# A mixture of four experts summed in two steps on two engines, and several side steps moved by one to four slots

**Trace summary.** How to read it: one execution, slowest core, us unless ns; L and a number is a source line. 1 busy time by engine, 2 the same in 40 slices (tenths; PEclk the granted TensorE clock), 3 DMA queues, 4 the chain that set the end, 5 groups by cost and what they waited for, 6 DMA issues and landing times.

```text
span 1463.3 us, 32157 instructions
## 1 busy us (share of the span) xinstructions
PE 1329.3 (91%) x12106; PEld 788.0 (54%) x12170; DVE 1204.2 (82%) x2378; ACT 928.3 (63%) x2028; POOL 742.8 (51%) x964
## 2 busy tenths in 40 slices
PE   5998589999999999999999999999999999999781
PEld 3887335555555555555555555555555555555341
DVE  6775698788989898989899898989898989888334
ACT  2454137766766767767676767676776766766761
POOL 4453223355555646464646555656555555634541
PEclk8999799999999999999999999999999999999995
DMA  6200661503333333333333324141423333330000
GB/s 237 98 34 9 71 74 20 65 9 45 44 39 50 40 49 40 50 39 50 40 50 38 51 28 57 17 58 19 59 30 45 45 39 50 40 49 3 7 6 5
DMA packets 59633, 65.83 MB, mean 45 GB/s; under 512 B 20312, under 2 KB 58200, under 8 KB 58456
## 3 DMA queue, kind: packets, MB, share of 16 engines
q1 hardware_dynamic: 59048, 62.59, 29.1%
q10 hardware_dynamic: 432, 1.20, 0.2%
HBM read 13.38 MB, written 2.90 MB: 11 GB/s over the span
## 4 chain that ended last, share of the span: by engine, by line
PE 68%; DVE 18%; ACT 6%; issue 5%; POOL 2%; DMA 1%; SPq 0%; ACTq 0%; POOLq 0%; DVEq 0%
PE PS L1230 17%; PE PS L1192 15%; PE PS L1207 13%; DVE NM L862 9%; PE PS L1242 4%; PE PS L1210 4%; ACT PT L671 3%; PE PS L1320 2%; PE PS L1328 2%; PE PS L1373 1%; DVE NP L862 1%; DVE S L885 1%; DVE YC L888 1%; PE PS L1350 1%; DVE OT L876 1%
## 5 line engine op out<-in xcount | busy, mean ns | idle before, releaser
L671 ACT ACTIVATE PT<-PS 128x392 f32<-128x392 f32 (+3 forms) x1408 | 685.1, 523 | 239.9 <-PE PS L1192 231.7
L862 DVE TENSOR_REDUCE NM<-PS 128x1 f32<-128x452 f32 (+4 forms) x1216 | 677.4, 586 | 84.1 <-PE PS L1210 44.6
L1207 PE MATMUL PS<-KA,QA 125*128 125x452 bf16 (+5 forms) x2048 | 487.5, 290 | 38.1 <-DVE NM L862 15.1
L1192 PE MATMUL PS<-QA,KA 128*128 128x392 bf16 (+3 forms) x1344 | 459.8, 345 | 39.1 <-ACT PT L671 38.3
L521 POOL TENSOR_SCALAR_AFFINE_SELECT PT<-PT 128x512 f32<-128x512 f32 (+1 forms) x384 | 255.7, 676 | 251.0 <-ACT PT L671 248.4
L1230 PE MATMUL PS<-PT,VA 128*32 128x196 f32 (+4 forms) x5120 | 306.2, 366 | 0.6 <-POOL PT L521 0.6
L1207 PEld LDWEIGHTS PS<-KA,QA 125*128 125x128 bf16 (+1 forms) x2048 | 186.8, 100 | 151.2 <-DVE NM L862 57.3
L1192 PEld LDWEIGHTS PS<-QA,KA 128*128 128x128 bf16 (+1 forms) x1408 | 142.6, 102 | 217.4 <-ACT PT L671 121.1
L1210 PE MATMUL PS<-MASKB,IDB 128*128 128x128 bf16 (+3 forms) x896 | 225.9, 252 | 0.0
L1230 PEld LDWEIGHTS PS<-PT,VA 128*32 128x32 f32 x5120 | 137.7, 109 | 148.9 <-issue 119.7
L862 DVE TENSOR_REDUCE NP<-PS 128x2 f32<-128x392 f32 (+1 forms) x192 | 112.5, 601 | 30.6 <-PE PS L1210 29.3
(11 more groups left out here) (210 smaller groups left out, 1448.3 us busy)
## 6 DMA issues: line engine op xcount, KB each, us to landing
QA<-Q SPq DMA_DIRECT2D x192, 177.0 KB, 6.4
X<-in_x SPq DMA_DIRECT2D x8, 1176.0 KB, 7.5
KA<-K SPq DMA_DIRECT2D x128, 44.2 KB, 6.8
KA<-K2B SPq DMA_DIRECT2D x64, 44.2 KB, 6.9
MT<-MK SPq DMA_DIRECT2D x64, 44.2 KB, 4.3
out<-OUT SPq DMA_DIRECT2D x16, 160.0 KB
H<-in_txt SPq DMA_DIRECT2D x8, 256.0 KB, 7.5
QA<-NT SPq DMA_DIRECT2D x32, 33.2 KB
```

Of the source, the lines that this page charges most:

```text
L671: act.activation(PT[j][0:r, e0:e0 + ne, lo - j * P:lo - j * P + w], PS[0:r, ring_bank(S_BANKS, p, slot), 0:ne * w].rearrange("p (e w) -> p ...
L862: dve.tensor_reduce(dst, PS[0:r, ring_bank(M_BANKS, 1 - p, slot), 0:ne * w].rearrange("p (e w) -> p e w", e=ne), AX.X, ALU.max, negate=Tru ...
L1192: pe.matmul(PS[0:r, ring_bank(S_BANKS, p, slot), 0:ne * w], KA[p][:, n, j * P:j * P + r], QA[p][:, h0:h0 + ne, lo:lo + w], start=True, sto ...
L1207: mm = pe.matmul(bank[:, e * w:(e + 1) * w], QA[q][0:P - MROWS, n * EXPERTS + e0 + e, s0:s0 + r], KA[q][0:P - MROWS, n, lo:lo + w], start= ...
```

**Starting point.**

- time, median of 3: 1468.23 us
- the profiled execution: 1465.51 us, span 1463.3 us, granted clock 0.973
- TensorE busy: 1329.3 us (91%)
- VectorE busy: 1204.2 us (82%)
- ScalarE busy: 928.3 us (63%)
- GpSimd busy: 742.8 us (51%)
- chain that ended last: TensorE 68%, VectorE 18%, ScalarE 6%, issue 5%, GpSimd 2%

**Task.**

```python
h = concat([patches @ W.T + b, txt], axis=1)               # (16, 708, 64)
h = h + linear_attention(layernorm(h))
x = layernorm(h)
sx = einsum('bsh,ndh->bnsd', x, hl_w) + hl_b               # 4 heads, d = 16
q = einsum('bnsd,neod->bneso', sx, wq)                     # 4 experts per head
k, v = per-head projections of sx
att = softmax(einsum('bnesd,bntd->bnest', q, k) * d**0.5 + causal)
out = where(pad, 0, einsum('bnest,bntd->bnesd', att, v))
gs = softmax(out_of_head @ gate_w + gate_b)                # over the 4 experts
mixed = einsum('bnsed,bnse->bnsd', out, gs)
hn = inner_layernorm(mixed + resid)                        # the "y" norm
hx = relu(where(fx == 0, 0, fx @ fc1_w.T + fc1_b)); hx = where(fx == 0, 0, hx @ fc2_w.T + fc2_b)
hx = inner_layernorm(hx + fx)                              # the "z" norm
h = h + hx * softmax(hx_of_token @ fgate_w.T)
```

**Patch.** The gated outputs of the four experts were stored with the expert innermost and summed by one reduction on VectorE. They are now stored with the expert outermost; GpSimd adds experts 2 and 3 onto 0 and 1 in place, and VectorE adds the two halves. Besides, the following move, in slots: the evacuation of the sums 27 to 29; the mixture 31 to 32; the first inner norm's start 35 to 38, and its multiply by the reciprocal deviation 9 to 10 slots after that start (the second norm keeps 9, and starts at 64 instead of 63); the projections' remainder from 2 to 4 slots and their casts from 8 to 9 slots after the projection; the fourth projection 45 to 42; the transpose for the first layer 50 to 53, the first layer 52 to 55, the transpose of the outputs 77 to 78.

```diff
-MASK_LAG, OT_AT, SEL_AT = 1, 27, 35
+MASK_LAG, OT_AT, SEL_AT = 1, 29, 35
...
-        MIXP = sb("MIXP", [P, HEADS * TILES, D, EXPERTS])
+        MIXP = sb("MIXP", [P, EXPERTS, HEADS * TILES, D])
...
-        OUT_LAG, NORM_LAG = 0, 9
+        OUT_LAG, Y_LAG, Z_LAG = 0, 10, 9
         A_AT = (2, 3, 5, 6, 9, 10)
-        RELU_LAG, REST_LAG, CAST_LAG = 0, 2, 8
-
-        PROJ_AT = (22, 31, 38, 45, 65, 74)
+        RELU_LAG, REST_LAG, CAST_LAG = 0, 4, 9
+
+        PROJ_AT = (22, 31, 38, 42, 65, 74)
         V_AT, TURN_AT, RESID_AT = (3, 7), (16, 19), 20
-        DEN_AT, MIX_AT, Y_AT = 17, 31, 35
-        FX_AT, FC1_AT, FC2_AT, Z_AT = 50, 52, 60, 63
-        FO_AT, FG_AT = 77, 82
+        DEN_AT, MIX_AT, Y_AT = 17, 32, 38
+        FX_AT, FC1_AT, FC2_AT, Z_AT = 53, 55, 60, 64
+        FO_AT, FG_AT = 78, 82
...
-                                pool.tensor_tensor(MIXP[:, k6, :, :].rearrange("p k d e -> p k e d"),
+                                pool.tensor_tensor(MIXP[:, :, k6, :].rearrange("p e k d -> p k e d"),
...
+                        if slot == DEN_AT + 9 + HEADS:
+                            pool.wait_ge(S("mixed"), HEADS * (b + 1))
+                            pool.tensor_tensor(MIXP[:, 0:2, :, :].rearrange("p e k d -> p (e k d)"),
+                                               MIXP[:, 0:2, :, :].rearrange("p e k d -> p (e k d)"),
+                                               MIXP[:, 2:4, :, :].rearrange("p e k d -> p (e k d)"), ALU.add).then_inc(S("mix_halved"), 1)
...
-                def inner_norm(name, b, slot, at, src, v, gain, bias, dst):
+                def inner_norm(name, b, slot, at, lag, src, v, gain, bias, dst):
...
-                    if slot == at + NORM_LAG:
+                    if slot == at + lag:
...
-                            dve.wait_ge(S("mixed"), HEADS * (b + 1))
-                            stage(dve.reduce_sum(Y[:, :, :], MIXP[:, :, :, :], AX.X), "mixture")
+                            dve.wait_ge(S("mix_halved"), b + 1)
+                            stage(dve.tensor_tensor(Y[:, :, :], MIXP[:, 0, :, :], MIXP[:, 1, :, :], ALU.add), "mixture")
```

More of the change, by code:

```diff
@@ L899, in inner_norm @@
                         stage(dve.tensor_tensor(YC[:, :, :], YC[:, :, :], s1(v + 1), ALU.mult), f"{name}_norm")
-                    if slot == at + NORM_LAG + 1:
+                    if slot == at + lag + 1:
                         done(dve, f"{name}_norm", b + 1)
                         stage(dve.tensor_tensor(YC[:, :, :], YC[:, :, :], gain[:, 0:1, :].broadcast_to((P, k24, D)), ALU.mult), f"{name}_gain")
-                    if slot == at + NORM_LAG + 2:
+                    if slot == at + lag + 2:
                         done(dve, f"{name}_gain", b + 1)
@@ L990, in iteration @@
                             stage(dve.tensor_tensor(Y[:, :, :], Y[:, :, :], R[:, :, :, :].rearrange("p n t d -> p (n t) d"), ALU.add), "y_in")
-                        inner_norm("y", b, slot, Y_AT, Y[:, :, :], 6, LNG, LNB, FX[:, :, :, :].rearrange("p t n d -> p n t d"))
+                        inner_norm("y", b, slot, Y_AT, Y_LAG, Y[:, :, :], 6, LNG, LNB, FX[:, :, :, :].rearrange("p t n d -> p n t d"))
                         if slot == FC1_AT + RELU_LAG + 1:
@@ L1001, in iteration @@
                             stage(dve.tensor_tensor(Y[:, :, :], Y[:, :, :], FX[:, :, :, :].rearrange("p t n d -> p (t n) d"), ALU.add), "z_in")
-                        inner_norm("z", b, slot, Z_AT, Y[:, :, :], 12, FNG, FNB, FO[:, :, :, :].rearrange("p t n d -> p (t n) d"))
+                        inner_norm("z", b, slot, Z_AT, Z_LAG, Y[:, :, :], 12, FNG, FNB, FO[:, :, :, :].rearrange("p t n d -> p (t n) d"))
                         bf = lambda x: S1[:, x, 0:TILES].rearrange("p (t o) -> p t o", o=1).broadcast_to((P, TILES, HEADS))
```

**Estimate beforehand.** It took TensorE as nearest to full, with VectorE carrying the chain around the mixture and first inner norm. 0.8 us per image over fifteen images gave 12 us, less 0.5 for the last: 1456.5 us, range 1445 to 1467.

**Outcome.** The kernel now needs 1.1% more time.

The changed kernel takes 1484.01 us, median of 4 runs (1483.49 to 1484.23), against 1468.28 us for the kernel before (1467.84 to 1468.46, 4 runs). The ratio is 1.0107, 95% interval 1.009 to 1.0125: slower by 15.7 us. The forecast was 1456.5 us.

The account below looks back on a forecast made before the run.

Parts of the forecast that it names:

- 2.2 us less there: Mixture and first inner norm: VectorE's chain shortens by about 2.2 us per image, of which 0.8 us was taken as gain.
- TensorE's room: 22 us stretch with mixture and first inner norm: TensorE busy 20.16 us, so 1.84 us idle to give.
- The sum itself: Whole kernel: fifteen images give 12 us, less 0.5 us for the last image, making 1456.5 us.
- one slot more of distance: First inner norm asks for GpSimd's power 0.88 us later after issue, removing most of a 1.0 us wait per image.
- the way to the other side: GpSimd's fullest stretch: masks late or VectorE waiting for the halved mixture, 0.5 us per image, 1475 us; chance slower 0.12.
- GpSimd's new addition: Mixture on GpSimd: one added addition of 768 elements, about 1.7 us; GpSimd then busy 16.72 of 22 us.
- bare on the chain: Last image: GpSimd's addition is exposed, 1.7 us against 1.2 us saved, so +0.5 us.
- 1.2 us saved on VectorE: Mixture on VectorE: a 1.75 us reduction becomes an addition of 0.55 to 0.57 us, returning 1.2 us per image.
- The prediction's 12 us: Steady state: a gain of 0.8 us per image over fifteen images gives 12 us.
- The term for the later evacuation: Sums evacuated two slots later: takes away part of VectorE's wait for TensorE there, 14.3 us in all.

**Why the prediction was wrong.**

**Which engine has room.** The prediction said that VectorE carries the chain in the stretch with the mixture and the first inner norm, and that 2.2 us less there would give 0.8 us per image. VectorE did become freer: busy 1188.0 us instead of 1204.2 us, the mixture 11.0 us instead of 28.0 us, its wait for GpSimd's power (the variance to the power -0.5, the norm's reciprocal deviation) 7.9 us instead of 18.6 us. None of it reached the end. VectorE's idle time before the row maxima grew from 84.1 to 126.6 us, and the kernel took 1484.01 us instead of 1468.28 us. TensorE's room, read as 1.84 us of 22, was at most that, since the trace of the kernel before has only 1344 of 1408 matmuls of the scores. The sum itself, 12 us less 0.5, comes to 1456.7 us and not 1456.5.

**The step that failed: what stands behind the power.** The prediction weighed the power by the one who waits for it, VectorE, and counted one slot more of distance as a gain. It did not set against this, in the sum, that the power starts three slots later and holds GpSimd for 4.2 to 4.5 us, while causal masks with a fixed hour stand behind it. It named this only as the way to the other side, with a chance of 0.12 and 0.5 us per image; measured it was 1.3 us per image (19.5 us over fifteen). The main cause of the loss is this: TensorE's weighted sums wait 27.0 us in 46 waits for masks that queue behind the power and the casts on GpSimd, where they waited 0.6 us before. Measured from VectorE's merging of the maxima, the power began 1.9 us later than before, and in one image the three waits were 1.01, 0.16 and 0.69 us. Moving the norm alone in the old kernel, with the old reduction and the old casts, gave a ratio of 1.013, as much as the whole change (1.0107). With the power made short in the changed kernel the mask waits fell to 1.0 us and the time to 1459.22 us; the same edit took the old kernel to 1458.44 us. By the ratios it is worth 1.6% in the changed kernel and 0.8% in the old one, so about 11 of the 15.7 us hang on the power's length at its new place, and the remaining 0.3% is within what the intervals leave open. The traces leave less: from the first mixture to the last, fifteen images, the change cost 19.5 us with the real power (1142.9 against 1123.4 us) and 0.1 us with the short one (1116.6 against 1116.5 us). Each trace is one execution; that of the kernel before was 2.8 us faster than its median, hence 19.5 and not 15.7 us.

**GpSimd's new addition.** Its size was right, 1.82 us measured for 1.7 us forecast, and in the changed kernel it does not itself delay a mask: GpSimd was idle for 3.28 us between it and the power. In the last image it lies bare on the chain, as forecast: VectorE waited 5.2 us there, against at most 3.4 us in the kernel before. Its cost is another. The halved mixture is ready only when GpSimd's four multiplications and the addition are done, so 1.2 us saved on VectorE stand against 1.82 us in the same chain ahead of the norm. With the two-step mixture alone, VectorE's addition one slot later and all else at its old place, VectorE waited 43.1 us for it and the kernel took 1502.03 us. The moves in the change hid that price, and the later norm is not among them: with the norm's start back in the changed kernel this wait stayed at 7.6 us in two waits. The casts and the remainders did it. At its old place a cast goes ahead of the addition on GpSimd; with the norm's start back, the casts late and the remainders back the wait was 18.4 us, with the remainders late as well 7.6 us.

**The gain.** The prediction's 12 us for the rest of the change were not found in any arrangement. With the power short in both, the changed kernel stands at 0.995 of the old and the old with the same edit at 0.992, so the rest gives nothing on balance. The term for the later evacuation was taken from waits of 14.3 us that were only four in the whole run; they fell to 13.7 us. And the later evacuation has a price that the sum did not have: in the changed kernel with the power short, TensorE's weighted sums waited for it 6.3 us in 14 waits, which the kernel before doesn't do. With the norm's start back in the changed kernel the mask waits were gone each time, but it took 1543.03 us (ScalarE waited 3.95 us per image in 13 images for a cast that had fallen behind the power), 1484.0 us with that cast ahead again, and 1480.08 us with the projections' remainders back too. All three have 6.3 us of waits for the evacuation, and the last one VectorE's wait of 0.83 us per image for the mixture. ScalarE's wait of 1.64 us for VectorE's centring is in the last two, but it was 1.76 us in the kernel before and is no loss of theirs. Splitting the power around the masks gave 1493.56 us: the masks for the first two of the three waits were in time, and VectorE waited 1.58 us per image for the second half.

**What stays open.** Moving the norm alone lost 19 us with only 11.5 us of direct waits for masks; TensorE's waits for VectorE's row maxima rose too, from 15.1 to 20.7 us, and those for ScalarE fell from 38.3 to 27.6 us, so the waits by themselves don't add up to the loss. What makes the two kernels with the norm's start and the cast back about 1% slower than the kernel before is not settled either. The later evacuation and the earlier fourth projection were not tried alone. Whether some arrangement makes the two-step mixture pay was not found.

**What to carry to other kernels.**

When a long instruction is moved on a side engine, look at the queue behind it, not only at who uses its result: list what follows it until the engine is next idle, and for each the moment at which another engine needs it. Here a power of 4.2 us had three masks behind it that TensorE needs, and 1.9 us later was enough to make them late. Places that were tuned together move together: undoing one of them alone took the kernel from 1484.01 to 1543.03 us.

**What the runs showed of the hardware.**

GpSimd's power is slow and nearly linear in its columns: 1345 ns for 128x6, 2267 ns for 128x12, 4177 ns for 128x24 (medians). Worked out from these, that is about 160 ns for a column and 0.4 us besides. A multiplication of 128x24 took 0.23 us.

VectorE's additions with two SBUF inputs became longer where GpSimd was at work. The addition of the mixture took 558 ns in the last image, with GpSimd idle beside it, a median of 660 ns in the changed kernel and 964 ns in the kernel with the two-step mixture alone; the reduction that it replaced took 1743 to 1755 ns in all 16 images. It can be GpSimd that pays instead. In the changed kernel with the norm's start, one cast and the projections' remainders put back, VectorE's addition took a median of 558 ns, and GpSimd's instructions on K2B became longer (minimum, median and maximum in ns, first and last start):

```profile
L574 POOL TENSOR_SCALAR K2B<-QR x32: 485/509/862, 123.5 to 1253.1; 64x354 bf16<-64x354 f32 x32
L576 POOL TENSOR_TENSOR K<-QR,K2B x32: 847/1200/1720, 124.2 to 1253.7; 64x354 bf16<-64x354 f32 x32
```

In the kernel before, the first took a median of 492 ns and at most 575 ns, the second a median of 852 ns and at most 870 ns. The Trainium skill, page "SBUF — State Buffer", section "SBUF: two separate sides", states that a VectorE operation with two SBUF inputs and a GpSimd operation that reads SBUF exclude each other on a shared port for the whole instruction. The traces agree with it in direction: the reduction has one input and never grew, the addition has two and did, up to 965 ns. They don't show the lock itself. So the change replaced an operation that GpSimd did not disturb here by one that it did, and the saving on VectorE was 17.0 us in all where the lone durations would give 16 times 1.2 us, 19 us.
